# Two per-tile stages of a graph-attention and expert layer done inside its edge loops, with the node tiles in ascending order of length

## What was changed

The items are placed in ascending order of the number of items of their tile (`rank_tiles`, which also leaves the order of the tiles in `eb.order`), so that the first k tiles of that order hold at most k times the mean. The work of `project_phase` on one tile is done inside the first edge loop, in the group of four steps three behind (`LAG = 3`), and that of `route_norm_phase` inside the second; both phases are gone, and what is left of the last tiles runs after the loop. Four copies of the group are written out ahead of the loop instead of one (`PEELED`), and the bank for the spread of target terms is one instead of two, the other going to the riding work. Node sums go to a DRAM buffer `mid` instead of `back`, an on-chip load of it rides in the expert loop; `expert_phase` writes unweighted results, each to its own row, and `combine_phase` loads two rows per node, weighs and adds them on chip and stores the output tile by tile. The expert weights are loaded in `route_phase`.

```diff
@@ build @@
+        keep.logits = k("logits", [P, NT, EXPERTS], F32)
...
+        keep.x_padded = dram("x_padded", [NT * P, D], F32)
+        keep.mid = dram("mid_x", [NT * P, D], F32)
+        keep.sent = dram("sent", [STEPS * CLEAR, D + 1], F32)
+        keep.back = dram("back", [(2 * NT + SLOT_TILES) * P, D], F32)
...
-            edge_phase(nc, keep, eb, 1, HEADS)
-            project_phase(nc, keep, eb, b1)
+            edge_phase(nc, keep, eb, 1, HEADS, b1=b1, x=x)
             shift_phase(nc, keep, eb, 2, 1)
-            edge_phase(nc, keep, eb, 2, 1, clear=keep.sent)
+            edge_phase(nc, keep, eb, 2, 1, b2=b2, gate_w=gate_w, clear=keep.sent)
...
-            route_norm_phase(nc, keep, fb, x, b2, gate_w, fw1, fw2, fb1, fb2)
-            route_phase(nc, keep, fb, gate_b)
+            route_phase(nc, keep, fb, gate_b, fw1, fw2, fb1, fb2)
...
@@ start_phase, VectorE @@
+                    done.then_wait(nc.vector.scalar_tensor_tensor(key[:, :], length[:, :], 8192.0, low[:, 0:NT],
+                                                                  ALU.mult, ALU.add))
+                    done.then_wait(tt(less[:, :, :], key[:, :].unsqueeze(1).to_broadcast([P, NT, NT]),
+                                      key[:, :].unsqueeze(2).to_broadcast([P, NT, NT]), ALU.is_lt))
+                    done.then_wait(nc.vector.tensor_reduce(rank[:, :], less[:, :, :], AX.X, ALU.add))
+                    done.then_wait(tt(less[:, :, :], less[:, :, :],
+                                      length[:, :].unsqueeze(1).to_broadcast([P, NT, NT]), ALU.mult))
+                    done.then_wait(nc.vector.tensor_reduce(begin[:, :], less[:, :, :], AX.X, ALU.add))
+                    done.then_wait(tt(end[:, :], begin[:, :], length[:, :], ALU.add))
+                    done.then_wait(tt(off[:, :], start[:, :], begin[:, :], ALU.subtract))
+                    same = less[0:1, :, :]
+                    done.then_wait(tt(same, rank[0:1, :].unsqueeze(1).to_broadcast([1, NT, NT]),
+                                      kp.col[0:1, 0:NT].unsqueeze(2).to_broadcast([1, NT, NT]), ALU.is_equal))
+                    done.then_wait(tt(same, same, kp.col[0:1, 0:NT].unsqueeze(1).to_broadcast([1, NT, NT]), ALU.mult))
+                    done.then_wait(nc.vector.tensor_reduce(order_f[:, :], same, AX.X, ALU.add))
+                    done.then_wait(nc.vector.tensor_copy(eb.order[:, :], order_f[:, :]))
...
+                    if t == COUNT_AT:
+                        count_windows()
+                    if t == RANK_AT:
+                        rank_tiles()
+                    if t == ITEMS_AT:
+                        place_items()
...
-def project_phase(nc, kp, eb, bias):
...
@@ edge_phase, SyncE @@
+                def store_table(k):
+                    t = tile_at(k)
+                    sp.wait_ge(kept, k * 2 + 2)
+                    sp.dma_start(kp.table[1][bass.ds(t * P, P), :], kp.acc[:, t, 0:D + 1]).then_inc(table_out, 16)
...
+                def load_x(k):
+                    t = tile_at(k)
+                    if not number(k) or k >= 1:
+                        sp.wait_ge(mid_begun, k)
+                    sp.dma_start(xt[:, :], kp.x_padded[bass.ds(t * P, P), :]).then_inc(x_in, 16)
+
+                def store_mid(k):
+                    t = tile_at(k)
+                    sp.wait_ge(mid_ready, k + 1)
+                    sp.dma_start(kp.mid[bass.ds(t * P, P), :], mid[:, :]).then_inc(mid_out, 16)
...
@@ edge_phase, ScalarE @@
+                def part_signs(k):
+                    act.wait_ge(turned, k + 1)
+                    for c in range(2):
+                        half = slice(c * P, (c + 1) * P)
+                        nc.scalar.activation(neg[:, half], side[:, half], ACT.Relu, bias=minus_bias[:, c:c + 1],
+                                             scale=-1.0)
+                        last = nc.scalar.activation(side[:, 256 + c * P:256 + (c + 1) * P], side[:, half], ACT.Relu,
+                                                    bias=bias[:, c:c + 1])
+                    last.then_inc(signs_ready, 1)
+                    act.wait_ge(signs_ready, k + 1)
+                    nc.scalar.activation(neg[:, :], neg[:, :], ACT.Exp, scale=-1.0).then_inc(exp_ready, 1)
+                def keep_product(k):
+                    t = tile_at(k)
+                    act.wait_ge(product, k + 1)
+                    nc.scalar.copy(kp.acc[:, t, 0:D + 1], side[:, 0:D + 1]).then_inc(kept, 1)
+                    nc.scalar.copy(eb.sd[:, t, 0:2], side[:, D:D + 2]).then_inc(kept, 1)
+                def share_sum(k):
+                    t = tile_at(k)
+                    act.wait_ge(share_ready, k + 1)
+                    nc.scalar.activation(side[:, 256:256 + D], kp.acc[:, t, 0:D], ACT.Copy, scale=share[:, 0:1]
+                                         ).then_inc(part_ready, 1)
+
+                def root(k):
+                    act.wait_ge(var_ready, k + 1)
+                    nc.scalar.activation(rs[:, 1:2], rs[:, 0:1], ACT.Sqrt).then_inc(std_ready, 1)
+
+                def keep_y(k):
+                    t = tile_at(k)
+                    act.wait_ge(turn_ready, k + 1)
+                    nc.scalar.copy(kp.acc[:, t, 0:D], y[:, :]).then_inc(y_kept, 1)
+                    act.wait_ge(turned, k + 1)
+                    nc.scalar.copy(yt[:, :], side[:, 0:D]).then_inc(yt_ready, 1)
...
+                def ride(way, turn):
+                    if first_layer and way == 1 and rides(turn):
+                        part_signs(turn - LAG)
+                    if first_layer and way == 3 and rides(turn):
+                        keep_product(turn - LAG)
+                    if not first_layer and way == 0 and rides(turn, LAG + 1):
+                        keep_logits(turn - LAG - 1)
+                    if not first_layer and way == 0 and rides(turn):
+                        share_sum(turn - LAG)
+                    if not first_layer and way == 1 and rides(turn):
+                        root(turn - LAG)
+                    if not first_layer and way == 3 and rides(turn):
+                        keep_y(turn - LAG)
...
@@ edge_phase, TensorE @@
+                def ride(way, turn):
+                    if first_layer and way == 1 and rides(turn):
+                        turn_tile(turn - LAG)
+                    if first_layer and way == 3 and rides(turn):
+                        multiply(turn - LAG)
+                    if not first_layer and way == 0 and rides(turn, LAG + 1):
+                        multiply(turn - LAG - 1)
+                    if not first_layer and way == 3 and rides(turn):
+                        turn_tile(turn - LAG)
                 def step(s, way, turn):
+                    ride(way, turn)
...
@@ edge_phase, VectorE @@
+                def begin_share(k, t):
+                    nc.vector.tensor_scalar(plus_tiny[:, 0:H], kp.acc[:, t, D:D + H], 1e-16, None, ALU.add
+                                            ).then_inc(rest_done, 1)
+                def end_share(k):
+                    dve.wait_ge(rest_done, k + 1)
+                    done = nc.vector.reciprocal(share, plus_tiny[:, 0:H])
+                    done.then_inc(share_done if first_layer else share_ready, 1)
+                def share_out(k, t):
+                    dve.wait_ge(share_done, k + 1)
+                    if not number(k) or k >= 1:
+                        dve.wait_ge(turned, k)
+                    nc.vector.tensor_tensor(
+                        y[:, :].rearrange("p (h f) -> p h f", h=H),
+                        kp.acc[:, t, 0:D].rearrange("p (h f) -> p h f", h=H),
+                        share.unsqueeze(2).to_broadcast([P, H, D // H]), ALU.mult).then_inc(turn_ready, 1)
+                def join_signs(k):
+                    dve.wait_ge(exp_ready, k + 1)
+                    if not number(k) or k >= 1:
+                        dve.wait_ge(product, k)
+                    nc.vector.scalar_tensor_tensor(yt[:, :], neg[:, :], -1.0, side[:, 256:256 + D], ALU.add, ALU.add
+                                                   ).then_inc(yt_ready, 1)
+                def begin_mid(k):
+                    dve.wait_ge(part_ready, k + 1)
+                    dve.wait_ge(x_in, (k + 1) * 16)
+                    if not number(k) or k >= 1:
+                        dve.wait_ge(mid_out, k * 16)
+                    nc.vector.tensor_tensor(mid[:, :], xt[:, :], side[:, 256:256 + D], ALU.add).then_inc(mid_begun, 1)
+                def end_mid(k):
+                    dve.wait_ge(mid_begun, k + 1)
+                    nc.vector.tensor_tensor(mid[:, :], mid[:, :], b2_all, ALU.add).then_inc(mid_ready, 1)
+                def finish_mid(k):
+                    dve.wait_ge(mid_ready, k + 1)
+                    nc.vector.bn_stats(st[:, :], mid[:, :]).then_inc(stats_ready, 1)
+                    dve.wait_ge(stats_ready, k + 1)
+                    nc.vector.bn_aggr(mv[:, :], st[:, :]).then_inc(aggr_ready, 1)
```

(175 more changed lines are left out.)

592 lines of the change are left out of this document (218 added, 374 removed).

## What the kernel has to compute

```python
def gat(x, src, dst, W, a_src, a_dst, b, heads):          # once with 4 heads, once with 1
    h = (x @ W).reshape(n, heads, -1)
    e = leaky_relu(al_s[src] + al_d[dst], 0.2)            # al_s = h.a_src, al_d = h.a_dst
    ex = exp(e - segment_max(e, dst)[dst])
    alpha = ex / (segment_sum(ex, dst)[dst] + 1e-16)
    return segment_sum(h[src] * alpha, dst) + b

h = elu(gat(layernorm(x), src, dst, W1, ..., b1, 4))
x = x + gat(h, src, dst, W2, ..., b2, 1)
z = layernorm(x)
probs = softmax(z @ gate_w + gate_b);  top 2 of 8 experts with weights we
out = x + sum over experts of we[:, e] * (gelu(z @ W1[e] + b1[e]) @ W2[e] + b2[e])
```

## Baseline

| | before |
|---|---|
| median of three runs | 5240.36 us |
| profiled execution, its own time | 5236.12 us |
| its span | 5234.5 us |
| PE busy | 3631.5 us (69%) |
| DVE busy | 3422.5 us (65%) |
| POOL busy | 3424.8 us (65%) |
| ACT busy | 1488.3 us (28%) |
| granted TensorE clock over the span | 0.766 |

### One profiled run, no edit

How to read it: one execution, slowest core, us unless ns; L and a number is a source line. 1 busy time by engine, 2 the same in 40 slices (tenths; PEclk the granted TensorE clock), 3 DMA queues, 4 the chain that set the end, 5 groups by cost and what they waited for, 6 DMA issues and landing times. The chain is left out here.

```text
span 5234.5 us, 76220 instructions
## 1 busy us (share of the span) xinstructions
PE 3631.5 (69%) x12542; PEld 2230.4 (43%) x12543; DVE 3422.5 (65%) x8917; ACT 1488.3 (28%) x3315; POOL 3424.8 (65%) x3626
## 2 busy tenths in 40 slices
PE   5477777777777777757777777777777774219996
PEld 4244444444444444434444444444444443206664
DVE  5677777777777777776777777777766776504442
ACT  3222222222222222342222222222222222103232
POOL 4577777777777777537777777777777772353332
PEclk8677777777777878777777777777777776559998
DMA  5344444444444444325555555555555555123334
GB/s 138 108 132 132 133 133 132 133 133 134 133 133 132 133 133 133 94 90 139 138 138 139 138 138 139 139 139 139 139 138 138 139 136 162 69 79 56 55 56 87
DMA packets 298785, 644.90 MB, mean 123 GB/s; under 512 B 74539, under 2 KB 132779, under 8 KB 298322
## 3 DMA queue, kind: packets, MB, share of 16 engines
q0 software_dynamic: 183376, 475.89, 34.8%
q1 hardware_dynamic: 106882, 156.45, 10.8%
q10 hardware_dynamic: 8480, 12.06, 0.7%
HBM read 583.32 MB, written 68.80 MB: 125 GB/s over the span
## 5 line engine op out<-in xcount | busy, mean ns | idle before, releaser
L999 POOL DMA_INDIRECT rows<-table,idx x3232 | 3055.9, 946 | 1025.7 <-issue 919.8
L1072 PE MATMUL bank<-rows,hit 128*128 128x260 f32 (+1 forms) x6464 | 2620.7, 549 | 1080.7 <-DVE acc L1134 1065.3
L1072 PEld LDWEIGHTS bank<-rows,hit 128*128 128x128 f32 x6464 | 1467.1, 256 | 2031.7 <-DVE acc L1134 1778.2
L1134 DVE TENSOR_TENSOR acc<-acc,bank 128x260 f32 (+1 forms) x3232 | 1356.0, 420 | 180.4 <-issue 34.9
L1125 DVE TENSOR_TENSOR rows<-rows,bank 128x1024 f32<-128x1024 f32 x808 | 946.3, 1212 | 1.3 <-ACT rows L1032 1.3
L1029 ACT ACTIVATE arg<-arg 128x32 f32<-128x32 f32 (+1 forms) x404 | 88.4, 219 | 2833.7 <-DVE arg L1118 2833.7
L1111 DVE TENSOR_TENSOR arg<-rows,bank 128x32 f32<-128x32 f32 (+1 forms) x404 | 71.6, 177 | 999.9 <-DMA rows<-table,idx 999.9
L1092 DVE TENSOR_TENSOR hit<-bank,dst_loc 128x256 f32<-128x256 f32 x1616 | 672.9, 417 | 0.1
L1023 ACT ACTIVATE hit_t<-gap,ones 128x1024 bf16<-128x1024 bf16 x404 | 464.0, 1148 | 20.7
L1018 ACT ACTIVATE gap<-loc,minus_node 128x1024 bf16<-128x1024 bf16 x404 | 462.6, 1145 | 10.2 <-DMA loc<-loc_row 6.3
L1061 PE MATMUL bank<-du,hit_t 128*128 x3232 | 375.1, 184 | 119.6 <-ACT hit_t L1023 80.0
(11 more groups left out here) (200 smaller groups left out, 1976.8 us busy)
## 6 DMA issues: line engine op xcount, KB each, us to landing
loc<-loc_row SPq DMA_DIRECT2D x404, 256.0 KB, 3.5
rows<-table,idx POOLq DMA_INDIRECT x3232
sent<-zeros SPq DMA_DIRECT2D x202, 68.5 KB
xe<-sent SPq DMA_DIRECT2D x106, 129.0 KB, 2.0
fw<-in_L_ffn_W ACTq DMA_DIRECT2D x16, 512.0 KB, 10.6
table<-acc POOLq DMA_DIRECT2D x49, 130.0 KB
table<-acc POOLq DMA_DIRECT2D x49, 128.5 KB, 2.4
back<-mid_tile POOLq DMA_DIRECT2D x49, 128.0 KB, 2.1
```

What stands on the lines that cost most here:

```text
L999: pool.indirect_dma_start(rows[:, way, n, 0:R], None, table, bass.IndirectOffsetOnAxis(idx[:, way, n:n + 1], 0)).then_inc(rows_in[way], 16)
L1072: nc.tensor.matmul(sum_bank[n % 4][:, 0:R], hit[:, way, n, :], rows[:, way, n, 0:R], start=True, stop=True).then_inc(summed, 1)
L1134: nc.vector.tensor_tensor(kp.acc[:, t, 0:R], kp.acc[:, t, 0:R], sum_bank[n % 4][:, 0:R], ALU.add).then_inc(added, 1)
```

## Forecast, written ahead of the run

The prediction took GpSimd's row gathers, not arithmetic, to set the 10 us step of the edge loops, and TensorE to bound the expert loop. Sum: 5240 - 81 - 143 + 62 + 12 = 5090 us, range 5040 to 5150.

## Measured

Run time went down by 4.7%.

The changed kernel takes 4994.18 us (median of four runs, 4992.04 to 4995.48), against 5240.77 us for the kernel before on the same chip: ratio 0.953, 95% interval 0.9516 to 0.9544, 246.6 us less. The profiled execution took 4995.48 us, with a span of 4993.7 us.

The account below looks back on a forecast made before the run.

Parts of the forecast that it names:

- GpSimd issues nothing there: Stretches after the two edge loops: GpSimd issues nothing from 2180 to 2315 us and from 4335 to 4518 us.
- the removed phases lay wholly on the path: After the two edge loops: what is removed lies fully on the path, 81 us saved after the first, 143 after the second.
- The riding work is free: Edge loops: 1.2 to 2.5 us of added VectorE work per tile fits its waits; the step stays at 10 us.
- The feared growth of the step to 10.8 us: Edge loops, rival: riding work holds rows back, step grows from 10.0 us, about 5410 us in all; chance of slower 0.05.
- the expert loop stays bound by TensorE: Expert loop: TensorE goes on setting its pace; the sum has no term for it.
- the end: End of the kernel: two arrays loaded, weighed, added and one stored, in place of a 22 us copy: plus 62 us.
- The guess of 85 us: Combining at the end: 66 us at the copy's rate, nearer 85 with loads waiting for seven sets.
- The ranking: Start: about 25 us of VectorE work before the first window gather, part of it in an existing stall: plus 12 us.
- The weights, now loaded beside the scatter of tokens: Routing and scatter: loading the expert weights there was expected to be hidden; the sum has no term for it.

## Review

### Why the direction was right and the size wrong

**The main cause of the gain: two phases left the path.** The work that followed each edge loop tile by tile is now done inside the loop. The kernel fell from 5240.77 to 4994.18 us, and 226.7 us of it are the stretches in which GpSimd gathered no rows: 134.9 us between the two edge loops became 52.7 us, and 183.0 us after the second became 38.6 us. The prediction says that GpSimd issues nothing there; it issued the stores of the two phases, but no gather. This step of the prediction, that the removed phases lay wholly on the path and that draining, the shift phase and the last tile keep what is left, missed neither stretch by more than 2 us. With only the end part of the change in place, both phases back, the kernel took 5194.43 us, 197.9 us more than the changed kernel measured beside it (4996.58 us, with plain stores that also wait for the one before, which held nothing). Both figures fit together: 19 us of the second stretch are not the norm phase's own work. ScalarE first issued the 18 loads of the expert weights, for 24.5 us, and the norm phase waited 13.49 us for its first square root; most of that goes as soon as the weights load during routing. The prediction counted these 19 us as the phase's, so that term came out right in part for another reason. The start costs the edge part some 6 to 9 us.

**The riding work is free, as forecast, because GpSimd sets the step.** The loops take 2019.5 and 2020.1 us with the riding work, and 2019.8 and 2019.9 us without. GpSimd issues a gather of 128 rows each 1.25 us (945 ns and 0.30 us between), 10.0 us for a step of eight; VectorE had some 2.5 us per step in which it waited for rows, and its wait fell from 999.9 to 896.4 us in all. The riding work, estimated at 1.2 us of VectorE per tile in the first loop and 2.5 us in the second, measures 1.3 and 2.4 us by its rows. The feared growth of the step to 10.8 us through in-order waits and ScalarE's switches between functions did not come, although the switches did (see the last section).

**The step that failed: "the expert loop stays bound by TensorE".** The prediction said this without a figure (TensorE is 94% busy there, which invites it), and it gave 0 us to a phase that fell by 71.3 us, from 4.74 to 4.10 us per tile over 106 tiles. The loop was held by two circles of nearly equal length, in which each step waits for the one before it until the next tile's turn begins. One went through ScalarE: the weighing of a result stood in its queue ahead of the next tile's GELU, and bias, weighing, GELU, turning and second product add up to 4.78 us in one turn of the trace. The other went through the store, which adds in DRAM: 1.54 us to issue, landed 3.8 us after its issue began, and only then may the next go. The change took both away. With the weighing alone put back the kernel took 5060.35 us at 4.73 us per tile; with the adding store and its wait alone put back it took 5052.06 us at 4.61 us per tile; with the wait alone before plain stores it took 4996.58 us at 4.10 us. So each circle holds the loop by itself, the weighing a little longer than the stores. Against the 4996.58 us these two times give an estimate: had only the weighing gone, some 55 of the 71 us would have stayed, and had only the adding stores gone, some 64. Only now does TensorE set the turn, 100% busy. The Trainium skill says it of the metric on its page "Trainium Kernel Development and Optimization", section "Performance Expectations": matmul busy time is a bad measure of how close a kernel is to its roof, because matmuls are pipelined. This trace agrees: at 94% the loop still had 0.64 us of each 4.74 us to give.

**A term that was mis-sized: the end.** Combining on chip was forecast to add 62 us and added 48.6 us: loading 12.8 MB and storing 6.4 MB took 70.7 us in place of the 22.1 us of the copy. The guess of 85 us allowed for loads that wait for one of the seven sets; what was measured is 19.2 MB in 70.7 us, 272 GB/s, close to the copy's 290 GB/s. The ranking was forecast at 12 us; the first gather came 9.0 us later, of which 3.4 us also show in the kernel with the end part alone, where nothing is ranked. The weights, now loaded beside the scatter of tokens, are hidden as forecast (168.7 us of routing and scatter before, 168.5 us after).

In sum the miss of 96 us against the forecast of 5090 us is the expert phase for 71 us, the end for 13 us, the other terms for 6 us, and some 5 us by which the profiled executions differ less than the medians.

### What to carry to other kernels

Find the engine that issues without a pause, price a step by it, and let whole phases of other engines ride in the waits it leaves: here some 200 us of phases went into two loops that did not lengthen by 0.5 us. An engine that is 94% busy in a loop is not yet the one that holds it: follow one turn around the circle (who waits for whom, what stands ahead of it in an in-order queue) and compare the lengths of all circles. When two of them are nearly equal, take away both, or little moves. If a transfer adds in memory and must wait for the one before, write to separate rows and add on chip: here that cost 48.6 us at the end, and it freed, with the weighing gone from the loop, 71.3 us.

### What the runs showed of the hardware

- A scatter of 128 rows of 1 KB by GpSimd takes 0.96 us to issue when it writes and 1.54 us when it adds. It has landed 2.4 us after its issue began when it writes and 3.8 us after when it adds. A wait for the one before cost nothing beyond the noise with plain stores (4996.58 us, ratio 0.9541 to the kernel before, against 0.953 without the wait) and 55.5 us more with adding ones (5052.06 us). The Trainium skill asks for such a wait where adding transfers can meet the same bytes ("DMA: Bandwidth & Descriptors", "Rules for kernel authors"); no run here took it away from adding stores.
- The second edge loop makes ScalarE load a function table twice per tile, once for the square root and once to go back to the exponential. The rows of 2300 to 4200 us after the change:

```profile
L1046 ACT ACT_TABLE_LOAD x46 | 59.0, 1283 | 0.8
L1013 ACT ACT_TABLE_LOAD x45 | 57.7, 1283 | 0.8
```

These 117 us lie within a loop that takes 2020.1 us with them and 2019.9 us without. The Trainium skill's 1283 ns for one ("ScalarE: Activation LUTs", "What ACT_TABLE_LOAD costs") is what the rows show. The loop's length shows no cost, as ScalarE has the time to spare.

- In the expert loop the weight load of the second product stands about 0.5 us in "issue" in each turn where the turning ahead of it waits for GELU (33.3 us in 63 turns with the weighing put back), and not at all in the changed kernel, where GELU is early. With the adding stores put back, 23.1 us in 59 turns remain although GELU ends 0.7 us before the turning there (4793.37 against 4794.04 us), so this is not the whole condition. It is one link of the circle through ScalarE. How much shorter the turn would be without it was not tried, and what the sequencer does in that time the traces do not say.
- Issuing transfers keeps an engine from its other work: in the kernel before, ScalarE issued 18 loads of 0.5 to 2 MB from 4355.62 to 4380.11 us, up to 3.20 us for one, and its first square root came only after them.
